# Second attention: GpSimd adds the exponentials of two key tiles ahead of their sum on TensorE, queries are stacked behind the row of maxima, and the first attention's maxima are dealt anew

### What is the reference?

```python
def _L1_xattn_ref(src, tgt, src_mask, tgt_mask, W_src, b_src, W_tgt, b_tgt, W_out, b_out):
    src_trans = (jnp.einsum('bsf,of->bso', src, W_src) + b_src) * src_mask[:, :, None]
    tgt_trans = (jnp.einsum('btf,of->bto', tgt, W_tgt) + b_tgt) * tgt_mask[:, :, None]
    src_key, src_val = jnp.split(src_trans, 2, axis=2)
    ...
    scores = jnp.einsum('bthd,bshd->bhts', q, k) / np.sqrt(HEAD_DIM)
    scores = jnp.where(src_mask[:, None, None, :] == 0, -jnp.inf, scores)
    attn = jax.nn.softmax(scores, axis=-1)
    tgt_update = jnp.einsum('bhts,bshd->bthd', attn, v).reshape(b, t, OUT_SIZE)
    cat_tgt = jnp.concatenate([tgt, tgt_update], axis=2)
    return jnp.einsum('btf,of->bto', cat_tgt, W_out) + b_out
```

### What was edited?

Four things, all in the two attentions.

1. `add_halves(b, q)` is new on GpSimd: it adds the exponentials of the two key tiles, 128x1024 numbers, into `pts`, which lies in the fourth quarter of `wring`. TensorE multiplies by ones only this sum, one key tile instead of two. It waits for it behind the products with the values (`pts_ready`). GpSimd's list in a round is now: first sum, rest of the keys, second sum, rest of the queries; in the last two rounds: both sums, then two of the four splits.
2. Since `pts` lies there, the load of expert 3 moves from the first attention to the end of the second, behind expert 0's.
3. SyncE's list in a round is now: store keys, key stack (behind the scores of batch `c - 1`), store queries, wait for `row_in`, query stack. The stacks of the first two batches keep the old list, save for those two waits, which they do not have.
4. The maxima of the first attention are dealt to the four sections as 5, 3, 3 and 5 instead of 4, 4, 4 and 4, on TensorE and, in step, on VectorE; in the last section `turn1` comes behind the two first maxima instead of ahead of them.

```diff
-                load_expert(sp, g, a, 3)
...
-                for h in range(4):
+                for h in range(6):
                     next_maximum(h)
...
                 maximum(2)
                 maximum(3)
+                maximum(4)
 
                 all_scores(1)
+                maximum(5)
...
+        pts = g.wring[:, 3, 0:2 * 4 * S].rearrange("p (q j c) -> p q j c", q=2, j=4)
...
                 store(c, s, k_lo, kparts, k_out, g.k_dram)
-                store(c, s, q_lo, qparts, q_out, g.q_dram)
-                if not (isinstance(c, int) and c < 2):
+                if isinstance(c, int) and c < 2:
+                    store(c, s, q_lo, qparts, q_out, g.q_dram)
+                else:
                     sp.wait_ge(sc_ready, 8 * (c - 1))
                     apart(sp)
                 stack(c, s, k_out, g.k_dram, ks, (0, 0, 1), k_in, c, 97)
+
+                if not (isinstance(c, int) and c < 2):
+                    store(c, s, q_lo, qparts, q_out, g.q_dram)
+                    sp.wait_ge(row_in, 16 * c)
+                    apart(sp)
                 stack(c, s, q_out, g.q_dram, qs, (0, 1, 0), q_in, B, 96)
...
             sp.wait_ge(pv_done, 2 * B)
             load_expert(sp, g, a, 0)
+            load_expert(sp, g, a, 3)
...
+            def add_halves(b, q):
+
+                pool.wait_ge(pt_ready, 8 * b + 4 * q + 4)
+                if not (isinstance(b, int) and b == 0):
+                    pool.wait_ge(pv_done, 2 * b + q - 1)
+                apart(pool)
+                nc.gpsimd.tensor_tensor(pts[:, q, :, :], pt[:, q, 0, :, :], pt[:, q, 1, :, :], ALU.add).then_inc(pts_ready, 1)
+
             def body(b, i, s):
-                if not (isinstance(b, int) and b >= B - 2):
-                    prepare(b + 2)
+                ahead = not (isinstance(b, int) and b >= B - 2)
+                add_halves(b, 0)
+                if ahead:
+                    rests(b + 2, kf, kparts, k_hi, k_lo)
+                add_halves(b, 1)
+                if ahead:
+                    rests(b + 2, qf, qparts, q_hi, q_lo)
...
-                for lhs, c in ((v, 0), (ones32, S)):
...
+                for k in range(QT):
+                    for j in range(4):
+                        r, h = 32 * j, 4 * q + j
+                        pe.matmul(ps[r:r + 32, PV, 0:S], v[:, s, k, h * DH1:(h + 1) * DH1], pt[:, q, k, j, :],
+                                  start=(k == 0), stop=(k == QT - 1), tile_position=(0, r))
+                pe.wait_ge(pts_ready, 2 * b + q + 2)
+                for j in range(4):
+                    r = 32 * j
+                    ins = pe.matmul(ps[r:r + 32, PV, S:2 * S], ones32[:, :], pts[:, q, j, :], start=True, stop=True,
+                                    tile_position=(0, r))
```

More of the change, by code:

```diff
@@ L463, in body @@
                 of_last(take_out, 0)
-                next_maximum(4)
+                next_maximum(6)
                 of_last(add_out, 0)
-                next_maximum(5)
+                next_maximum(7)
                 of_last(statistics, 0)
-                next_maximum(6)
-                next_maximum(7)
+                next_maximum(8)
                 of_last(take_sums, 1)
                 of_last(take_out, 1)
-                next_maximum(8)
+                next_maximum(9)
                 of_last(add_out, 1)
-                next_maximum(9)
+                next_maximum(10)
                 of_last(statistics, 1)
-                for h in range(10, 13):
-                    next_maximum(h)
+                next_maximum(11)
+                next_maximum(12)
                 if ahead2:
@@ L686, in body @@
                 all_scores(2)
+                maximum(8)
                 if not first:
                     turn_out(b - 1, 1, ahead2)
-                maximum(8)
                 maximum(9)
@@ L692, in body @@
                 maximum(10)
-                maximum(11)
                 if ahead:
@@ L697, in body @@
                 all_scores(3)
+                maximum(11)
+                maximum(12)
                 if ahead2:
                     turn1(b + 2, s, 1)
-                maximum(12)
+                values(b, s, 2)
                 maximum(13)
-                values(b, s, 2)
                 maximum(14)
@@ L1018, in attn1 @@
         o_done, x_done, rec_ready, chain = sem("b_o_done"), sem("b_x_done"), sem("b_rec"), sem("b_chain")
-        own_done, own_read = sem("b_own_done"), sem("b_own_read")
+        own_done, own_read, pts_ready = sem("b_own_done"), sem("b_own_read"), sem("b_pts")
         ps = g.ps
```

16 lines of the change are left out of this document (3 added, 13 removed).

### What does the profiler show before the change?

One profiled execution on the slowest core, in us unless ns is written; L12 is line 12 of the kernel. 1 busy time (PEld: TensorE's weight loads), 2 busy tenths in 40 slices (PEclk: granted clock), 3 DMA queues, 4 the chain that ended last, 5 costly groups with the idle time before them and its releaser, 6 DMA issues. The chain is left out here.

```text
span 1332.1 us, 27916 instructions
## 1 busy us (share of the span) xinstructions
PE 1197.3 (90%) x9678; PEld 1034.4 (78%) x9678; DVE 763.0 (57%) x1759; ACT 543.7 (41%) x930; POOL 516.4 (39%) x698
## 2 busy tenths in 40 slices
PE   1998869998899975999779999999999999999992
PEld 0444437776677753999779999999999999999991
DVE  4677647785566675999634545444454545445441
ACT  1566641112342423777524443444444344444430
POOL 4433112221011151333221555555655556555544
PEclk9999979999999987999989999999999999999997
DMA  7511110004746434111157788888988888898822
GB/s 207 199 41 42 22 40 1 0 0 109 171 132 158 108 80 152 31 37 36 42 194 295 266 288 274 285 283 267 307 277 287 265 292 279 273 302 282 285 26 25
DMA packets 92932, 221.74 MB, mean 166 GB/s; under 512 B 15297, under 2 KB 64441, under 8 KB 92474
## 3 DMA queue, kind: packets, MB, share of 16 engines
q1 hardware_dynamic: 68986, 192.01, 42.9%
q0 software_dynamic: 19712, 24.79, 9.3%
q10 hardware_dynamic: 4160, 4.00, 1.0%
HBM read 197.75 MB, written 24.12 MB: 167 GB/s over the span
## 5 line engine op out<-in xcount | busy, mean ns | idle before, releaser
L2290 PE MATMUL ps<-xt,wring 128*128 128x160 f32 x3072 | 441.3, 300 | 0.7 <-ACT xt L2223 0.7
L2290 PEld LDWEIGHTS ps<-xt,wring 128*128 128x128 f32 x3072 | 422.8, 191 | 7.7 <-issue 6.6
L2157 DVE TENSOR_TENSOR gt<-ps,sil 128x384 f32<-128x384 f32 x128 | 71.0, 555 | 324.0 <-ACT sil L2230 324.0
L2107 POOL DMA_INDIRECT out<-za,to_a x64 | 103.7, 1620 | 204.0 <-DVE zq L2188 93.0
L2230 ACT ACTIVATE sil<-ps 128x480 f32<-128x480 f32 x128 | 73.2, 572 | 259.8 <-PE ps L2290 259.8
L121 PE MATMUL ps<-w_hi,gt_hi 128*128 128x256 f32 x384 | 115.3, 300 | 0.0
L121 PE MATMUL ps<-w_lo,gt_hi 128*128 128x256 f32 x384 | 108.4, 282 | 0.0
L121 PE MATMUL ps<-w_hi,gt_lo 128*128 128x256 f32 x384 | 108.4, 282 | 0.0
L2245 ACT ACTIVATE gt_hi<-gt 128x384 fp32r<-128x384 f32 x128 | 67.0, 524 | 95.6 <-DVE gr L2158 95.6
L416 DVE TENSOR_REDUCE qpad<-ps 128x2 f32<-128x512 f32 x128 | 83.4, 685 | 26.6 <-PE ps L596 26.0
L2110 POOL DMA_INDIRECT out<-zq,to_b x64 | 85.6, 1337 | 19.5 <-issue 19.5
(11 more groups left out here) (264 smaller groups left out, 2471.5 us busy)
## 6 DMA issues: line engine op xcount, KB each, us to landing
wring<-in_experts SPq DMA_DIRECT2D x148, 768.0 KB, 5.7
w2x<-in_experts SPq DMA_DIRECT2D x32, 768.0 KB, 7.7
wring<-in_experts SPq DMA_DIRECT2D x16, 576.0 KB, 6.4
ks<-k_dram SPq DMA_DIRECT2D x24, 256.0 KB
qs<-q_dram SPq DMA_DIRECT2D x24, 256.0 KB
k_dram<-kparts SPq DMA_DIRECT2D x8, 512.0 KB, 2.9
q_dram<-qparts SPq DMA_DIRECT2D x8, 512.0 KB, 3.3
ctx_t<-in_ctx_t ACTq DMA_DIRECT2D x6, 512.0 KB, 3.9
```

The costliest lines, as they stand in the source:

```text
L2107: pool.indirect_dma_start(a["out"], bass.IndirectOffsetOnAxis(ap=to_a[:, s % 2:s % 2 + 1], axis=0), za[:, s, :], None, compute_op=ALU.add) ...
L2157: dve.tensor_tensor(gt[:, s % 2, f, :], up[:, :, 0:P], sil[:, h, :, 0:P], ALU.mult)
L2290: ins = pe.matmul(ps[:, UP + 2 * h + n, f * CAP:(f + 1) * CAP], w1[s % RING][:, d, c:c + P], xt[:, s, d, :], start=(d == 0), stop=(d == 1))
```

### How fast was the old version?

| What | us |
|---|---|
| median of 3 runs (1330.9 to 1335.73) | 1333.73 |
| the profiled execution, its own time | 1333.79 |
| its span, first to last instruction | 1332.1 |
| TensorE busy, share of the span | 1197.3, 90% |
| VectorE busy | 763.0, 57% |
| ScalarE busy | 543.7, 41% |
| GpSimd busy | 516.4, 39% |

### What did the forecast say?

TensorE bounds both attentions, by its instructions plus its stands, in the second chiefly for the row of maxima. The terms -3.5 - 5.4 - 6.6 - 4.0 + 1.8 + 0.2 = -17.5 us gave 1316.3 us, range 1305 to 1328.

### Did it help?

| What | before, us | after, us |
|---|---|---|
| median of 6 runs each, beside each other | 1334.01 | 1315.1 |
| lowest and highest | 1330.9 to 1336.92 | 1311.71 to 1318.92 |
| the profiled execution, its own time | 1333.79 | 1313.27 |
| its span | 1332.1 | 1311.3 |
| TensorE busy | 1197.3 | 1187.1 |

The stages say where it went. The second attention's first product comes at 306.50 where it came at 310.2, 3.7 us earlier; the stage behind it, routing, starts at 501.69 instead of 520.0, so the second attention gave 14.6. Routing and experts take 809.6 us where they took 812.1; over the fourteen traces of this document they take 809.6 to 814.3 whatever was changed ahead of them, so those 2.5 us belong to no edit.

The account below looks back on a forecast made before the run.

Parts of the forecast that it names:

- First attention, −3.5: First attention's maxima dealt 5, 3, 3, 5: each round 0.5 or 0.6 us shorter, over six full rounds -3.5 us.
- Rival C: First attention: the third maximum stalls and sections 1 and 2 do not shrink, +8 for -3.5, 1327.8 us; chance 0.08.
- The sums, −5.4: Second attention: eight steps with ones instead of sixteen, 0.45 us less each time, twelve on TensorE's path: -5.4 us.
- the row, −6.6: Second attention: the row of maxima lands in 1.95 us, TensorE's stand goes, 1.3 us in each of rounds 1 to 5.
- The difference is the company: Row of maxima takes 5.0 us against 1.95 because key stack, query store and query stack fill the DMA engines.
- Query stack in time by 2 us; sums in slack of 7.7 us: Second attention: query stack lands 2 us before the next maxima; GpSimd's 2.35 us sum has 7.7 us; neither waited for.
- From round 5 to 6, −4.0: Second attention: TensorE's 2.69 us stand for the row and 1.54 for VectorE's held product go, less 0.2 of issue.
- Whether TensorE slows there still, I leave open: Round 6's eight projection products, 3.78 us where 1.89 is usual: half rate may stay or go, -1.9 at low end.
- One product held later, +1.8: Round 6: GpSimd's subtractions or next sum meet VectorE's products for the last projection, one hold of 0 to 2.8 us.
- Tail +0.2, expert 3's load 0: End of second attention: GpSimd's queue takes what half the products save, +0.2 us; expert 3's load issues before stage end, 0.
- Rival A: GpSimd's sums hold VectorE: fully exposed 1353.9 us, chance 0.07; milder, 2 us in each of five rounds, 1326, chance 0.08.
- Rival B: Second attention: the row stays slow or the query stack lands late, losing -6.6 and 2.5 of -4.0: 1325.4 us; chance 0.11.

### Why was the prediction right, step by step?

The time and the sum were right (−17.5 forecast, −18.9 by the medians, −18.3 at the start of routing), and most of the terms too. That the sum fits so closely is partly luck: two wrong terms cancelled, and so did a third with a loss where nothing was edited.

- **First attention, −3.5.** Right in mechanism, too small in size. Rounds 1 to 6 gave 4.5, some 0.75 each where 0.5 or 0.6 was forecast; the round shown takes 16.67 us, below the sign of 16.8 to 17.0. Section by section it was +0.6, −1.0, −1.0 and +0.6, forecast +0.7, −0.9, −0.9, +0.6. Then 0.3 was lost again in round 0, which takes 15.9 to 18.5 us over the traces with this dealing, and 0.5 ahead of it, where nothing was edited: −3.7 at the second attention's start. The layer of experts between takes the same in both traces. Rival C is out.
- **The sums, −5.4, and the row, −6.6.** Rounds 0 to 4 hold ten of the twelve steps with ones and all five rows: 11.1 forecast, 11.3 measured. Apart, the row brings 7.0 (the five rounds with the new list alone, 106.2 us against 113.2) and the ones 4.3 behind it (101.9), 0.43 each, the lowest of the prices named. What I did not see is that the ones are worth this only where the row is free: alone they cost 13 us.
- **The row's mechanism.** "The difference is the company" was right: 2.0 us alone, 2.8 to 4.2 beside the key stack, 5.0 and 7.0 beside both. But I put the gain on the wait that the change adds. The run without it shows the same time; the order does it, since in these rounds the query store alone holds the query stack back until the row is ahead. The wait in the old order would have brought most of it as well.
- **Query stack in time by 2 us; sums in slack of 7.7 us.** Right: no wait for the stack in the list, and the sums' slack towards TensorE is 5 and 7 us in round 5 (ends at 450.15 and 454.97, used at 455.30 and 462.00). GpSimd's sum takes 2.36 us, forecast 2.35. Slack towards the key stack, whose rest stands behind the first sum, is less, and the prediction did not count it: twice the length costs up to 1.4 us a round.
- **From round 5 to 6, −4.0.** Too large by 1.6. The stand for the row went (round 5 is 3.3 shorter, 0.86 of it by the ones), and the held product went with its 1.54. But round 6 did not get shorter by it: the projection stayed at half rate and other operations joined it, at a granted clock of 0.76 over the round where it had been 0.83. "Whether TensorE slows there still, I leave open" was the right place to doubt; the bound that I gave for the clock was 1.9 on the side of gain alone, and it should have stood on both.
- **One product held later, +1.8.** It cost nothing in the profiled execution, where round 6 was slow: the product at its end took 1.19 us instead of 0.42, and TensorE did not stand for it. In the trace without the wait it came in full, twice: 2.74 and 2.35 us. With −4.0 too large by 1.6 and this one too poor by 1.8, the sum came out; that is luck.
- **Tail +0.2, expert 3's load 0.** Round 7 takes 18.98 us in both. SyncE issues both loads from 493.09 to 497.2, before the stage ends.
- **Rival A** did not happen in rounds 1 to 5, where the product stays at 0.42 to 0.43 us. Its mechanism is real: in the trace without the wait a sum held the product in round 7 for 2.35 us, and TensorE stood 2.48 us for it. **Rival B** is what the sums do without SyncE's new list, and dearer than I put it: 1345, not 1325.

### What carries over to other kernels?

Before work is moved to an idle engine, look at what is queued behind it there: here the sums cost nothing to the engine that waits for them, and 3 us a round to a store two places further on, until the transfers were put in another order. A wait that frees a small transfer is worth its price only if something else doesn't already hold the large one back; take the wait and the order apart before you explain by one of them. Where a stage thins out at its end, a shorter wait may not be time saved: TensorE can lose it again at its lower clock, or to the next operation that was hidden behind the wait.

### What did the runs show of the hardware?

- A row of 8 KB on ScalarE's queue lands 2.0 us after issue with no stack in flight, and as fast with a stack on SyncE's queue issued 0.5 us behind it (one row); 2.8 to 4.2 us with the key stack issued 3.5 to 4.5 us ahead of it; 7.0 us with the query stack 1.0 us ahead as well.
- The rate of TensorE in the thin rounds differs between traces whose instructions there are the same. Round 6 took 19.95 us at a mean granted clock of 0.76 and 16.56 at 1.00; rounds 6 and 7 together 36.2 to 41.4. In round 6 of the changed kernel TensorE had no stand longer than 1.15 us ahead of the drop. Extra products in such gaps held 1.00 through both rounds in all four traces that had them.
- At the start of the layer of experts the low clock goes on after the gaps are over. In the changed kernel three-part products from 190.07 to 199.85 us come 0.43 us apart, where they come 0.23 apart afterwards, though TensorE had work all the time; in the trace of the dealing alone the full clock is back at 191. From the end of the first attention to the start of the second the traces without extra products there take 125.7 to 128.9 us: a spread of 3.2, more than most edits of this document.
- A product held by GpSimd ends 0.3 us after GpSimd's operation, whether that is a subtraction or a sum. A normalisation with one SBUF tensor and two columns of scalars was held too (3.81 us for two that take 0.73) and ended 0.15 us after the subtraction.
